# Local layers of an adaLN block: another fixed order of work on each engine

### What does this kernel compute?

```python
x = h_t                                    # (4, 1024, 128)
# ... adaLN gates, layer norm and latent attention of 8 heads, over all 1024 tokens ...
h = layernorm(x) * (1 + cb) + sb
for l in range(2):                         # the local layers
    t = shift_token(h)                     # half of the columns come from the token before
    q, k, v = split(t @ wqkv[l])           # 8 heads of 64
    q, k = rotary_xpos(l2norm(q) * qs[l], l2norm(k) * ks[l])
    o = local_attention(q, k, v)           # windows of 64, each sees itself and the one before
    h = h + o @ wo[l]
    t = layernorm(shift_token(h)) * lg[l] + lb[l]
    a, g = split(t @ w1[l] + b1[l])        # 2 x 341 columns
    h = h + (a * gelu(g)) @ w2[l] + b2[l]
x = x + gb * h
```

### What does the change do?

New numbers stand in the tables `TILE_AT`, `HALF_AT`, `GROUP_AT`, `SHARE_AT` and `LOAD_AT`. The functions of the stages and the number of instructions of each kind stay as they are. Where two numbers of stages of one engine now stand the other way round, the engine takes these stages in the other order. In full, with the tables that are as they were left out:

```diff
--- before.py
+++ after.py
@@ -937,64 +937,64 @@
 
 
 TILE_AT = dict(
-    q=(1.83, 7.07, 12.09, 18.84, 27.30, 51.63, 73.32, 78.95, 93.49, 99.89),
-    k=(2.69, 7.93, 12.95, 19.70, 31.14, 53.35, 74.18, 81.86, 94.35, 101.94),
-    v=(5.75, 10.76, 16.87, 26.44, 38.20, 56.04, 77.25, 86.72, 97.47, 103.88),
-    q_out=(2.90, 8.14, 13.29, 21.41, 31.93, 52.70, 74.39, 80.20, 94.60, 100.97),
-    k_out=(4.27, 9.23, 14.38, 22.50, 33.02, 54.55, 75.77, 84.10, 95.69, 108.33),
-    v_out=(6.82, 11.83, 18.96, 30.45, 39.49, 57.11, 78.32, 87.92, 99.64, 107.34),
-    rot_q=(4.36, 9.37, 15.48, 25.05, 33.29, 54.17, 75.86, 81.43, 95.88, 102.19),
-    rot_k=(5.68, 10.70, 17.45, 23.73, 36.81, 55.78, 77.56, 85.33, 98.50, 109.56),
-    sin_q=(4.36, 14.26, 24.42, 34.57, 45.00, 53.93, 75.62, 83.54, 96.08, 103.21),
-    sin_k=(5.83, 11.24, 18.36, 31.79, 43.52, 56.87, 77.10, 85.91, 97.55, 109.56),
-    add_q=(7.31, 17.05, 27.20, 37.37, 47.78, 55.56, 78.57, 87.38, 99.03, 107.96),
-    add_k=(8.62, 15.74, 25.89, 36.04, 46.47, 58.38, 80.26, 88.69, 100.34, 111.07),
-    sum_k=(7.07, 12.09, 19.56, 28.32, 38.66, 58.41, 79.54, 86.72, 101.26, 111.13),
-    rnorm=(7.32, 12.82, 20.94, 28.53, 39.02, 59.92, 79.73, 87.45, 103.50, 111.32),
-    newton=(7.93, 13.43, 21.86, 29.16, 39.73, 60.53, 80.34, 88.06, 104.74, 111.93),
-    norm_q=(9.93, 21.79, 29.16, 39.99, 49.13, 62.38, 81.58, 90.01, 106.65, 112.57),
-    norm_k=(12.71, 19.83, 28.51, 42.87, 50.44, 61.73, 82.89, 91.79, 106.00, 114.79),
-    qT=(11.62, 23.15, 30.71, 41.34, 50.64, 63.89, 85.09, 91.36, 108.12, 113.93),
-    kT=(13.81, 20.56, 29.35, 43.73, 52.49, 62.45, 83.69, 92.84, 106.71, 115.50),
-    qT_out=(12.33, 23.79, 31.44, 41.98, 51.28, 64.53, 86.96, 92.20, 109.42, 114.70),
-    kT_out=(14.45, 21.21, 29.99, 44.37, 53.13, 63.17, 84.33, 93.48, 107.35, 116.14),
-    score=(15.16, 24.42, 32.43, 45.43, 54.21, 66.04, 88.43, 95.42, 110.40, 117.06),
-    weigh=(28.25, 36.07, 44.34, 59.35, 69.12, 79.91, 100.85, 108.64, 121.49, 126.58),
-    o_out=(30.94, 38.53, 47.31, 63.86, 70.33, 81.29, 107.83, 109.91, 123.01, 127.79),
-    proj=(35.04, 39.27, 48.09, 65.17, 71.54, 82.82, 111.80, 112.88, 124.26, 128.53),
-    x_out=(36.56, 40.35, 49.17, 66.25, 72.62, 83.90, 113.18, 114.08, 125.34, 129.61),
-    gate_x=(37.36, 41.30, 51.09, 66.57, 73.92, 85.01, 113.89, 115.44, 125.66, 129.93))
+    q=(1.83, 7.07, 11.99, 18.84, 27.30, 51.33, 73.32, 78.95, 93.09, 97.77),
+    k=(3.55, 7.33, 12.65, 19.70, 30.41, 52.75, 74.19, 78.96, 94.51, 102.24),
+    v=(5.45, 10.46, 16.97, 26.14, 38.20, 54.94, 76.85, 84.79, 97.47, 105.38),
+    q_out=(2.90, 10.84, 12.89, 21.41, 31.93, 52.70, 74.39, 80.70, 94.20, 100.97),
+    k_out=(5.47, 8.43, 13.98, 22.70, 33.02, 54.33, 75.77, 81.59, 95.69, 107.93),
+    v_out=(6.82, 11.43, 18.46, 29.24, 38.69, 57.11, 78.72, 88.72, 99.85, 108.14),
+    rot_q=(4.86, 10.10, 16.18, 24.03, 32.29, 54.27, 75.79, 83.03, 95.33, 104.44),
+    rot_k=(5.68, 9.20, 17.85, 23.67, 36.81, 55.18, 76.39, 82.43, 96.41, 109.56),
+    sin_q=(3.56, 13.86, 24.42, 34.97, 45.00, 53.93, 76.42, 82.74, 95.78, 103.21),
+    sin_k=(6.13, 11.24, 17.86, 34.36, 43.52, 57.17, 77.10, 81.41, 97.55, 108.06),
+    add_q=(7.31, 18.65, 27.20, 35.87, 47.78, 55.56, 79.27, 87.68, 99.33, 107.86),
+    add_k=(11.62, 17.24, 25.59, 34.94, 45.37, 60.18, 78.76, 87.09, 99.24, 110.67),
+    sum_k=(5.87, 11.79, 18.43, 25.62, 38.66, 59.21, 77.14, 84.22, 99.81, 111.13),
+    rnorm=(7.32, 12.42, 19.94, 26.74, 40.12, 59.33, 80.03, 87.75, 103.20, 111.72),
+    newton=(7.93, 13.43, 20.41, 28.86, 42.05, 60.53, 80.34, 87.46, 104.74, 112.53),
+    norm_q=(8.44, 21.79, 29.16, 39.99, 49.13, 62.68, 80.78, 89.61, 106.65, 112.57),
+    norm_k=(12.61, 20.13, 28.81, 43.17, 49.52, 60.93, 81.13, 91.79, 106.40, 114.79),
+    qT=(11.22, 24.55, 30.42, 41.34, 50.64, 62.99, 84.80, 92.36, 108.12, 112.83),
+    kT=(14.21, 20.56, 29.35, 43.73, 51.49, 62.45, 80.82, 92.44, 106.71, 115.50),
+    qT_out=(12.33, 24.19, 31.94, 41.98, 51.28, 65.83, 87.26, 91.90, 109.42, 114.70),
+    kT_out=(13.45, 20.18, 29.99, 44.37, 53.13, 64.47, 83.83, 93.48, 107.75, 116.14),
+    score=(16.16, 24.82, 32.43, 44.13, 53.61, 65.24, 87.83, 94.72, 111.70, 116.76),
+    weigh=(27.45, 37.57, 44.04, 59.35, 69.12, 79.51, 100.85, 107.42, 121.49, 126.28),
+    o_out=(30.34, 37.93, 47.31, 65.16, 71.83, 83.09, 103.93, 110.31, 123.01, 127.79),
+    proj=(33.61, 39.27, 48.09, 64.37, 71.34, 83.12, 112.20, 112.48, 125.46, 128.53),
+    x_out=(34.76, 45.55, 50.67, 67.05, 75.62, 85.33, 114.38, 114.39, 127.14, 129.61),
+    gate_x=(39.66, 41.30, 52.59, 66.97, 73.92, 84.21, 114.19, 114.64, 133.66, 139.93))
 
 HALF_AT = dict(
-    maximum=((16.80, 18.77), (26.37, 27.67), (34.61, 35.91), (47.04, 47.76), (57.76, 59.18), (67.65, 69.72), (90.04, 90.76), (97.20, 100.61), (112.53, 113.44), (118.67, 119.97)),
-    exp=((17.52, 19.49), (27.09, 29.00), (35.33, 36.91), (47.81, 49.39), (58.47, 60.39), (68.37, 70.82), (90.76, 92.98), (98.19, 102.06), (113.25, 115.47), (119.38, 121.56)),
-    divide=((19.42, 21.08), (29.76, 30.64), (38.38, 38.52), (49.42, 51.34), (60.22, 62.38), (70.37, 72.40), (92.83, 94.56), (100.48, 103.64), (115.44, 117.18), (121.33, 123.23)),
-    share=((20.48, 23.11), (30.48, 33.26), (38.68, 41.31), (51.10, 52.46), (60.42, 63.70), (70.58, 72.61), (93.03, 94.77), (101.90, 104.68), (116.34, 117.69), (121.53, 123.43)),
-    turn=((21.83, 25.82), (32.00, 34.61), (40.14, 42.66), (55.61, 57.82), (61.77, 67.44), (72.63, 75.26), (96.82, 98.57), (103.44, 106.04), (118.46, 120.03), (122.98, 125.13)),
-    turn_out=((22.47, 27.02), (32.64, 35.26), (40.78, 43.52), (57.11, 58.53), (62.52, 68.30), (73.27, 78.89), (97.85, 99.83), (104.08, 106.68), (119.32, 120.67), (123.62, 125.77)))
+    maximum=((17.50, 18.73), (25.57, 26.43), (33.11, 33.12), (46.74, 47.57), (55.78, 57.38), (67.95, 69.13), (90.04, 91.81), (96.40, 100.01), (111.73, 114.54), (118.67, 119.97)),
+    exp=((17.52, 21.94), (26.73, 29.00), (35.33, 36.91), (48.21, 49.39), (57.67, 59.32), (68.37, 72.32), (90.76, 92.98), (99.69, 101.76), (113.25, 115.17), (119.08, 121.26)),
+    divide=((18.22, 20.48), (29.17, 31.14), (37.78, 38.52), (49.21, 51.89), (60.22, 62.38), (69.37, 72.40), (92.43, 93.86), (99.84, 103.64), (115.44, 117.18), (120.98, 124.03)),
+    share=((20.49, 24.11), (29.88, 34.06), (39.48, 42.11), (51.90, 53.26), (60.42, 63.70), (70.78, 74.11), (92.23, 94.37), (101.90, 104.68), (115.54, 119.39), (121.23, 125.63)),
+    turn=((20.83, 25.82), (30.84, 34.31), (40.14, 43.50), (56.34, 57.82), (61.77, 65.77), (72.63, 75.56), (97.12, 98.57), (102.64, 106.04), (118.46, 120.03), (122.68, 124.43)),
+    turn_out=((21.27, 26.42), (32.64, 36.76), (42.65, 43.53), (57.12, 57.61), (65.17, 68.30), (73.27, 76.84), (97.90, 99.83), (104.58, 107.08), (118.92, 120.97), (124.62, 126.77)))
 
 GROUP_AT = dict(
-    turn_x=(37.17, 51.41, 75.04, 93.27, 114.40, 129.93),
-    turn_x_out=(38.35, 51.84, 75.48, 94.42, 115.19, 130.40),
-    turn_x_shift=(38.13, 51.84, 75.47, 94.13, 115.57, 130.36),
-    mean=(39.06, 52.92, 75.93, 95.21, 116.03, 130.82),
-    cen=(39.48, 53.78, 77.18, 95.63, 116.80, 131.46),
-    cen2=(39.99, 54.23, 77.63, 96.78, 117.25, 131.91),
-    var=(40.57, 56.90, 78.11, 97.25, 118.89, 132.37),
-    rstd=(41.00, 57.60, 78.81, 97.68, 120.83, 133.00),
-    hn=(42.62, 59.83, 79.88, 101.65, 122.84, 133.88),
-    down=(49.23, 70.21, 89.83, 109.74, 133.15, 139.61),
-    r_out=(50.11, 71.75, 91.41, 110.88, 134.69, 141.15))
+    turn_x=(37.17, 51.01, 74.18, 92.87, 114.40, 129.93),
+    turn_x_out=(37.15, 51.44, 75.18, 93.82, 114.89, 130.70),
+    turn_x_shift=(38.13, 51.84, 75.78, 93.83, 115.57, 130.37),
+    mean=(38.97, 52.52, 76.33, 94.21, 116.33, 130.52),
+    cen=(40.66, 53.48, 75.98, 94.43, 116.50, 131.46),
+    cen2=(40.29, 54.63, 77.33, 96.78, 118.25, 131.91),
+    var=(40.57, 56.90, 78.11, 96.95, 118.59, 131.47),
+    rstd=(41.00, 58.97, 78.81, 97.68, 120.04, 132.20),
+    hn=(42.62, 59.83, 79.58, 101.65, 123.64, 133.88),
+    down=(48.23, 70.61, 89.43, 109.44, 133.15, 141.11),
+    r_out=(49.51, 72.05, 91.31, 111.18, 134.99, 141.45))
 
 SHARE_AT = dict(
-    up=((43.09, 47.45), (60.44, 64.32, 67.87), (81.00, 84.24, 87.58), (102.81, 107.48), (123.41, 127.68, 131.25), (134.48, 135.54, 137.71)),
-    gelu=((43.94, 47.75), (61.83, 65.38, 68.17), (82.07, 85.30, 87.88), (103.97, 107.78), (124.47, 128.74, 131.55), (135.54, 137.71, 138.01)),
-    hidden=((43.39, 48.41), (60.74, 67.18, 68.95), (81.30, 87.10, 88.66), (103.11, 108.33), (123.71, 130.74, 132.31), (134.78, 138.23, 138.78)))
+    up=((43.49, 47.85), (60.44, 62.52, 67.97), (80.50, 84.54, 85.08), (102.81, 106.68), (123.41, 128.48, 130.82), (132.48, 137.74, 139.91)),
+    gelu=((43.94, 50.75), (61.23, 68.08, 68.17), (86.10, 86.11, 87.58), (106.53, 116.78), (125.27, 128.44, 131.25), (133.81, 133.82, 133.83)),
+    hidden=((38.89, 47.56), (63.24, 67.18, 68.65), (80.20, 86.80, 86.86), (103.11, 107.94), (123.71, 130.36, 132.31), (136.28, 138.23, 138.78)))
 
 LOAD_AT = dict(
-    load=(1.08, 3.55, 14.30, 50.42, 72.41, 91.86),
```

(5 more changed lines are left out.)

### What did one profiled run look like?

The page is one execution under the profiler, slowest core; times in us unless marked ns, Lnnn a source line. Parts: engine busy times, 40 slices in busy tenths (PEclk is TensorE's granted clock), DMA queues, the critical chain, the costliest instruction groups (busy, mean ns, idle before and its releaser), DMA issues.

```text
span 290.7 us, 6834 instructions; the slowest of 8 cores (280.0 to 290.7 us)
## 1 busy us (share of the span) xinstructions
PE 256.5 (88%) x2507; PEld 170.6 (59%) x2507; DVE 203.5 (70%) x444; ACT 169.7 (58%) x451; POOL 177.9 (61%) x188
## 2 busy tenths in 40 slices
PE   5999689999999999999779789788899799888883
PEld 5678475455455555458445457665675465666772
DVE  2525967978988979337788869769567879886222
ACT  2543205765766655740364778766857958966640
POOL 8002901979999858960697868947427939874200
PEclk9999966999999999999989999999999999999999
DMA  6994000000000000000011011010101010110000
GB/s 159 234 311 181 1 0 2 1 2 3 0 2 2 0 3 3 2 2 2 0 36 36 2 37 39 6 34 2 36 2 37 1 38 2 36 43 1 2 18 19
DMA packets 4256, 9.76 MB, mean 34 GB/s; under 512 B 880, under 2 KB 1808, under 8 KB 3968
## 3 DMA queue, kind: packets, MB, share of 16 engines
q1 hardware_dynamic: 4224, 9.33, 12.1%
HBM read 6.41 MB, written 0.29 MB: 23 GB/s over the span
## 4 chain that ended last, share of the span: by engine, by line
PE 22%; DVE 14%; ACT 10%; issue 5%; ACTq 0%; DVEq 0%
PE bank_a L1182 5%; ACT local_probs L1334 4%; DVE local_rot L1401 2%; PE bank_t L1189 2%; PE bank_sc L1204 2%; PE bank_f L1263 2%; PE bank_p L121 2%; DVE local_ssq L1404 2%; PE bank_ol L1227 2%; DVE local_newton L1417 2%; DVE local_neg_max L1437 1%; PE bank_p L1213 1%; ACT L1369 1%; PE bank_f L1273 1%; PE bank_a L1236 1%
## 5 line engine op out<-in xcount | busy, mean ns | idle before, releaser
L743 ACT ACTIVATE probs<-bank_s 128x464 f32<-128x464 f32 x80 | 42.9, 556 | 17.0 <-PE bank_s L634 13.3
L776 DVE TENSOR_REDUCE max_part<-bank_m 116x1 f32<-116x512 f32 x80 | 51.1, 674 | 2.1 <-PE bank_m L605 1.8
L931 POOL TENSOR_TENSOR sums<-sums,probs 128x580 f32<-128x580 f32 x28 | 39.6, 1415 | 4.0
L1535 POOL TENSOR_TENSOR local_probs<-local_probs,local_rsum 128x512 f32<-128x512 f32 x20 | 21.2, 1061 | 26.7 <-DVE local_rsum L1442 26.6
L1334 ACT ACTIVATE local_probs<-bank_sc,local_neg_max 128x128 f32<-128x128 f32 x80 | 28.2, 371 | 15.4 <-DVE local_neg_max L1437 15.4
L1182 PE MATMUL bank_a<-ffn,rows_hT 128*128 128x512 f32 x60 | 31.3, 620 | 4.7 <-DVE local_rot L1401 3.9
L605 PE MATMUL bank_m<-k,q 128*116 128x512 f16 x80 | 32.4, 410 | 3.1 <-DVE max_part L776 3.1
L931 POOL TENSOR_TENSOR sums<-probs 128x580 f32<-128x580 f32 x16 | 22.6, 1413 | 19.5 <-ACT probs L743 18.4
L633 PE MATMUL bank_s<-q,k 128*128 128x116 f16 (+1 forms) x128 | 32.2, 293 | 0.3 <-ACT probs L743 0.3
L634 PE MATMUL bank_s<-q,k 128*128 128x116 f16 (+1 forms) x128 | 31.9, 291 | 0.0
L1520 POOL TENSOR_TENSOR local_rot_sin<-local_qk,rope_l 128x256 f32<-128x256 f32 x40 | 29.3, 758 | 3.3 <-ACT local_qk L1303 3.3
(11 more groups left out here) (209 smaller groups left out, 590.3 us busy)
## 6 DMA issues: line engine op xcount, KB each, us to landing
ffn<-in_ffn SPq DMA_DIRECT2D x2, 1668.0 KB, 16.9
v_mix<-v_now SPq DMA_DIRECT2D x20, 128.0 KB, 2.4
mla_vo<-in_mla_vo SPq DMA_DIRECT2D x1, 644.0 KB, 7.6
rope<-in_rope SPq DMA_DIRECT2D x1, 640.0 KB, 18.4
early<-in_early SPq DMA_DIRECT2D x1, 322.0 KB, 5.4
x<-in_x_own SPq DMA_DIRECT2D x1, 320.0 KB, 3.3
mla_qk<-in_mla_qk SPq DMA_DIRECT2D x1, 260.0 KB, 6.4
wmod<-in_wmod SPq DMA_DIRECT2D x1, 256.0 KB, 6.5
```

Source lines behind the costliest of these rows:

```text
L743: act.activation(out, of, ACT.Exp).then_inc(exp_done, 1)
L776: dve.tensor_reduce(max_part[0:T, u % 2, t, j:j + 1], bank_m[(u * MAXIMA + i) % NMB][0:T, :], AX.X, ALU.max, negate=True).then_inc(max_fre ...
L931: pool.tensor_tensor(sums[:, u % 2, n, :], before, probs[:, t, :], ALU.add).then_inc(sum_step, 1)
L1535: pool.tensor_tensor(probs[:, t.two, h], probs[:, t.two, h], rsum[:, t.two, h, :, None].to_broadcast([P, PAIRS, P]), ALU.mult).then_inc(p_ ...
```

### What were the times without the change?

| | before |
|---|---|
| time, median of 3 | 291.99 us (291.97 to 292.03) |
| profiled execution: its time / span of its slowest core | 292.47 / 290.7 us |
| TensorE, VectorE, ScalarE, GpSimd busy in the span | 88%, 70%, 58%, 61% |
| spans of the cores | 280.0 to 290.7 us |

### Did it help?

New time over old: 1.0162, so slower.

| | before | after |
|---|---|---|
| time, median | 291.98 us | 296.39 us |
| ratio to before | | 1.0162 (95% interval 1.0111 to 1.0214) |
| profiled execution: its time / span of its slowest core | 292.47 / 290.7 us | 295.45 / 293.7 us |
| TensorE, VectorE, ScalarE, GpSimd busy in the span | 88%, 70%, 58%, 61% | 88%, 68%, 58%, 61% |

The kernel became slower by 4.4 us; 290.5 us was forecast. The ratio rests on the executions at 295.84 and 296.94 us; one at 318.07 us, with four cores at a low clock, and the profiled one, whose cores 0 to 3 have a median span 2% longer than that of the others (287.6 and 282.0 us), are not in it.

What follows compares the result with a forecast made beforehand. No engine alone was taken to bound the local layers; time is lost where the engine heading the chain stands behind a piece that could wait. 292.0 - 0.4 - 0.8 - 0.3 = 290.5 us, range 288.4 to 292.4 us.

Steps and rivals of the forecast that it cites:

- Early key work moves behind the next tile's sines: Local layers, ahead of the end: the swap seems to trade waits; counted within -0.3 us for such swaps in sum.
- -0.3 us for all swaps ahead of the end: Local layers before the end: third group's Gelus and early key work seem to trade waits, -0.3 us together, wide error.
- The counter-case of 293.2 us: Middle: third group's Gelus wait behind copies, TensorE stalls over 1.5 us; 293.2 us; chance of slower by over 0.2%: 0.18.
- -0.4 us for turning the second half of tile 9's probabilities ahead of tile 8's projection: End, tile 9: turn starts about 0.4 us sooner, and the projection fills the wait for its copy: -0.4 us.
- -0.8 us for the last group's first up product ahead of the down product: End, last group: up product starts at 279.6 instead of 280.41, down product hides under the 1.28 us table load: -0.8 us.

### Why was the prediction wrong?

The main cause of the slowdown is lost TensorE clock, behind a longer idle stretch at the start of the local layers; a smaller part is the order between tile 6 and tile 9. The local layers are measured here from the first normalised row to the last addition, and so are the places named in them. With the order of tile 0 and the first part of tile 1 alone put back to that of before, the new kernel took 292.68 us instead of 296.39; with that part alone changed the old kernel took 294.99 us against 291.86. That the clock is the larger part is seen within one execution of the new kernel: seven cores kept it and needed 150.2 to 150.3 us for the local layers, the slowest core lost it twice and needed 154.4 us.

- **"Early key work moves behind the next tile's sines", and this only trades waits.** This step failed. It looked at the key work on GpSimd and not at which bank a product takes. The v product of tile 1 takes the bank that q of tile 1 leaves, and the new order copies and rotates k before q, so TensorE stood idle for 3.18 us instead of 2.12 us. Where the clock held, that cost little: such a core is 0.4 us late at the scores of tile 0, against a core of the kernel before that did lose clock there. But on the slowest core the granted clock fell to 0.50, the 1.2 GHz level, for 6.8 us; the v product took 2.05 us instead of 1.10, and the core was 3.4 us late at the scores of tile 0. A second fall, of 3.4 us, came with another idle stretch, of 2.07 us, at 49 us, and cost 1.2 us more. Its local layers took 154.4 us, against 150.3 us on the seven cores that kept the clock and 149.4 us in the kernel before, where all eight cores fall once, for 3.4 us.
- **The clock was in no term of the sum.** The page before showed the clock at eight tenths in one slice of the local layers (145 to 153 us); the forecast doesn't use it and takes every wait at its length.
- **-0.3 us for all swaps ahead of the end.** Wrong in sign and size as a sum. Those between the start and tile 6 did win 0.3 us: with the start alone put back, core 0 reached the scores of tile 6 at 95.54 us against 95.87 before. Those behind it lost more, so that a core that kept its clock was 2.0 us behind at the scores of tile 9. With the old order up to the middle of tile 6 and the new one behind it the kernel took 292.87 us against 291.86. Its core 0 lost 2.1 us between the scores of tile 6 and those of tile 9: TensorE waited 0.61 and 0.78 us at the rows of the next layer and the turns of tile 7, and the second half of tile 6 was turned so late that the weighing idled 0.83 us for its copy.
- **The counter-case of 293.2 us**, the Gelus of the third feed-forward group behind a copy, would have put the loss there. They were not it: on core 0 of the new kernel tile 5's projection was added 2.2 us late (91.05 against 88.83 us), but by the scores of tile 6 it was 0.2 us ahead of the kernel before.
- **-0.4 us for turning the second half of tile 9's probabilities ahead of tile 8's projection.** Right: between the scores of tile 9 and its last addition core 0 went from 1.98 to 1.56 us behind, 0.42 us.
- **-0.8 us for the last group's first up product ahead of the down product.** Right, and 0.70 us in size (from 1.56 to 0.86 us behind at the last addition). With the order changed from the last tile on alone, the kernel took 290.92 us against 291.88, ratio 0.9960 (0.9946 to 0.9974).

On a core that kept its clock the parts add up: 2.0 - 0.4 - 0.7 = +0.9 us, measured against a kernel that itself loses its clock once. With the start put back and that same fall on both sides the rest of the order costs 0.65 us (150.07 against 149.42 us); what both orders would take at full clock throughout wasn't measured cleanly. The median moved by 4.4 us since the time is that of the slowest core, and a core that comes late has no slack for what its clock loses. In the profiled execution it adds up: core 1 began its local layers 2.0 us earlier than the slowest core before (136.84 against 138.82) and needed 5.0 us more, which makes the 3.0 us between 292.47 and 295.45. The other executions of the new kernel have no trace, but the mean clock of their slowest core (0.965 over 294.1 and 295.2 us) fits the same two falls. What stays open is why one core kept its clock and another did not after the same idle stretch and the same work ahead of it (7.44 and 7.42 us busy in 9.50). The Trainium skill, in "TensorE: Matmul & The Clock Gate", Part 1, says that the monitor of TensorE's activity runs freely, so that one kernel meets it at another phase in another run. Both kinds of core in one execution agree with that; no run here set the phase.

### What carries over to other kernels?

When a fixed order is redrawn, ask of each swap which buffer the next product of TensorE takes and which reader frees it, and look at the idle stretches of TensorE and the granted clock behind them, not only at the busy times: here one that cost 0.4 us where the clock held cost 3.4 us on the one core that sets the time. Compare a stage by its own length on every core, since the time before it varied by up to 11 us here (128.0 to 138.8 us). And where the table is in keys, change it in pieces and keep the piece that pays: here the order of the last tile and group alone was worth 1.0 us, and the rest of the redrawn order lost it.

### What the hardware did that was not expected

- The falls of the clock move. Filling the idle stretch of TensorE at the start with 40 passes (4.63 us) took the fall there away on all eight cores, in both orders; then the clock fell at about 49 us on five cores in the new order, and from 148 us on in seven in the old one. Each such fall cost 1.1 to 1.4 us, and the old kernel became slower by 2.2 us (294.02 against 291.86).
- An idle stretch of 2.1 us was enough to go with a fall: it was 2.12 to 2.15 us ahead of the one that all eight cores of the kernel before show. It did not have to: seven cores of the new kernel stood idle for 2.06 to 2.09 us at 46 us and for 3.18 us at the start and kept their clock. And the falls from 148 us on came behind shorter stretches: on core 6 before, of 1.50 and 1.26 us. So the length of one stretch doesn't tell here whether the clock falls.
- At the start the longer stretch made the fall rarer and longer. Behind 2.12 to 2.15 us all 32 cores of four traced kernels fell for 3.4 us (the old one, and those with the new order only behind tile 6, only behind the start, or only at the last tile). Behind 3.18 us 4 of 16 cores fell, one for 3.4 and three for 6.8 us.
- The table load of ScalarE took 1.28 us each time, and in the kernel before it began 0.08 us behind the product that it waited for, and the Gelu at 282.81, 0.01 us behind the load's end (281.52 + 1.28). The Trainium skill, in "ScalarE: Activation LUTs", "What ACT_TABLE_LOAD costs", has 1283 ns for the load, and the trace agrees. The same section of the Trainium skill counts about 1380 ns of drain on top for a switch of tables; here, with the engine idle for 2.44 us ahead of the load, the rows leave no room for it.
